# Context keys and values projected inside the self attention that runs before, and a bound's operations laid between quarters

### What does this kernel compute?

```python
# blocks 1 and 2 (block 2 also turns q and k by a rotary table, in self and in cross attention)
scores = einsum('bhqd,bhkd->bhqk', Q, K) / sqrt(8)
out = einsum('bhqk,bkhd->bqhd', softmax(scores), V)
# block 3, self attention: the same in windows of 64 tokens
# block 3, cross attention
k, v = split(ctx @ w_kv + b_kv)
scores = einsum('bqhd,bkhd->bhqk', q, k) / sqrt(8)
top_s, top_i = top_k(scores, 16)
out = sum(softmax(top_s) * v[top_i])
```

### What was edited?

`project_heads` for a cross attention now projects the queries only. The context keys (8 pieces per pair) and values (8 groups, 26 tiles per pair) are projected inside the self attention of the same block, between its steps: TensorE does one key piece after every second step and one value group after the others. In blocks 1 and 3 ScalarE writes the exact and high parts and VectorE copies the values; in block 2 VectorE does the rotary products, ScalarE the high part and the values. GpSimd does the subtractions (and the rotary addition), VectorE the middle part. The self attention's maxima go through two single PSUM banks, in turns with the value groups, in chunks of 512 scores for 1024, and its transposed scores keep to one pair of banks to the end. The self attention gets its own value and key part tiles. The key DMA for slot 0 starts in the self attention, those for the other slots at the start of the query projection. In the top-16 stage the three operations of a row's bound are laid behind the first three quarters of the next row, and phase A runs 3 quarters further ahead.

```diff
-    k_tokens = k_room[:, 0:HEADS * N].rearrange("p (h n) -> p h n", h=HEADS)
+    k_tokens = k_room[:, 3 * GROUP * CTX - HEADS * N:].rearrange("p (h n) -> p h n", h=HEADS)
...
-    rope_ctx = part(3072, [2, CTX])
+    rope_ctx = part(4096, [2, CTX])
+    self_k = shared[:, 7298:7298 + 3 * N // 2].bitcast(BF16).rearrange("p (i n) -> p i n", i=3)
+    self_values = part(8066, [2 * PAIR, VROW])
+    context_rest = [part(8738 + 512 * i, [512]) for i in range(2)]
...
-         rope_loaded, filled, picked) = [s.take() for _ in range(13)]
-        act_picked, dve_picked = s.take(), s.take()
+         filled, picked, act_picked, dve_picked) = [s.take() for _ in range(14)]
         q_jobs = PAIR if rope else 1
+        jobs = len(split_jobs)
         tokens_only = slots_filled is None
-        jobs_needed = 2 * q_jobs if tokens_only else q_jobs + 4
 
         picks = [(q_stack, q_parts, q_jobs, h) for h in range(HEADS)]
         if tokens_only:
-            picks += [(k_tokens, k_parts, 2 * q_jobs, h) for h in range(HEADS)]
+            picks += [(k_tokens, self_k, jobs, h) for h in range(HEADS)]
         if not rope:
             pick_banks = (6, 7, 2, 3)
         elif tokens_only:
             pick_banks = (6, 7, 0, 1)
         else:
-            pick_banks = (6, 7)
+            pick_banks = (6, 7, 4, 5)
...
-                    sp.wait_ge(lo_done, jobs_needed)
-                    for u in range(slots_filled):
+                    for u in range(1, slots_filled):
                         if u == 3:
                             sp.wait_ge(filled, 1)
                         load_key_parts(sp, u, slots_filled)
-                        if u == 1:
-                            copy_key_parts(sp, 0, slots_filled)
...
+                for i in range(len(picks)):
...
-    def attention(kind, v_bias):
+    def attention(kind, v_bias, context=None):
...
+        if context:
+            key_jobs, value_groups, w_v, rope = context
+            (p_ready, exact_done, hi_done, rest_done, mid_done, lo_done, turned, rotated, v_ready,
+             v_done) = [s.take() for _ in range(10)]
+            context_exact = [normed, tmp_a]
+        chunks = {"cross": 16, "self": 4, "window": 1}[kind]
         smalls = 4 if cross else 3
         keys_of = tile_rows if cross else (lambda t: P)
-        lead = {"cross": 21, "self": 6, "window": 4}[kind]
+        lead = {"cross": 21, "self": 12, "window": 4}[kind]
...
-            return 0 if n >= spare_from and n % 2 else 4
+            return 0 if n >= spare_from and n % 2 and not context else 4
...
+        turns = [("maxima", c) for c in range(lead)]
+        for n in range(steps):
+            turns += [("maxima", c) for c in range(first_chunk[n], first_chunk[n + 1])]
+            if context and n % 2 == 1 and n // 2 < len(value_groups):
+                turns.append(("values", n // 2))
+        turn_of = {kind_and_index: i for i, kind_and_index in enumerate(turns)}
...
+        def value_copy(i, k):
+            src, tile = value_groups[i][k]
+            rows, bank = src.shape[1], turn_of["values", i] % 2
+            dst = values[0:rows, tile, 0:HEADS * VH].rearrange("p (h c) -> p h c", c=VH)[:, :, 0:HD]
+            return dst, ps[0:rows, bank, k * D:(k + 1) * D].rearrange("p (h d) -> p h d", d=HD)
+
+        def add_turned(pool, c):
+            n = key_jobs[c][0].shape[1]
+            exact = context_exact[c % 2][:, 0:n]
+            pool.wait_ge(turned, 2 * (c + 1))
+            pool.tensor_tensor(exact, exact, tmp_b[:, 0:n], ALU.add).then_inc(rotated, 1)
...
+                if context:
+                    sp.wait_ge(lo_done, len(key_jobs) // PAIR)
+                    load_key_parts(sp, 0, 4)
+                    copy_key_parts(sp, 0, 4)
...
+                def wait_for_turn(at):
+
+                    if at >= 2:
+                        earlier, i = turns[at - 2]
+                        pe.wait_ge(max_done if earlier == "maxima" else v_done, i + 1)
 
                 def phase_a(n):
                     u, c = n // chunks, n % chunks
                     if cross and c == 0:
                         pe.wait_ge(k_copies[u % 4], 32 * (u // 4 + 1))
-                    if n >= 2:
+                    if cross and n >= 2:
                         pe.wait_ge(max_done, n - 1)
-                    bank = 2 * (n % 2)
+                    if not cross:
+                        wait_for_turn(turn_of["maxima", n])
+                    bank = 2 * (n % 2) if cross else turn_of["maxima", n] % 2
...
-                        for i in range(4):
-                            j, qt = (4 * c + i) // 2, i % 2
-                            mm = pe.matmul(ps[:, bank + i // 2, (i % 2) * TOK:(i % 2 + 1) * TOK],
-                                           query(SCORE_ROWS, u, j, qt * P, P), key(SCORE_ROWS, u, j, 0, TOK),
-                                           start=True, stop=True)
+                        for qt in range(2):
+                            mm = pe.matmul(ps[:, bank, qt * TOK:(qt + 1) * TOK], query(SCORE_ROWS, u, c, qt * P, P),
+                                           key(SCORE_ROWS, u, c, 0, TOK), start=True, stop=True)
...
+                def context_keys(c):
+                    src, wk, wr, b_, cos, sin, dst = key_jobs[c]
+                    n = src.shape[1]
+                    if rope:
+                        if c >= 1:
+                            pe.wait_ge(turned, 2 * c)
+                        pe.matmul(ps[:, 2, 0:n], wk, src, start=True, stop=True)
+                        pe.matmul(ps[:, 3, 0:n], wr, src, start=True, stop=True).then_inc(p_ready, 1)
+                    else:
+                        if c >= 2:
+                            pe.wait_ge(exact_done, 2 * (c - 1))
+                        pe.matmul(ps[:, 2 + c % 2, 0:n], wk, src, start=True, stop=True).then_inc(p_ready, 1)
+
+                def context_values(i):
+                    at = turn_of["values", i]
+                    wait_for_turn(at)
+                    for k, (src, tile) in enumerate(value_groups[i]):
+                        mm = pe.matmul(ps[0:src.shape[1], at % 2, k * D:(k + 1) * D], src, w_v, start=True, stop=True)
+                    mm.then_inc(v_ready, 1)
+
+                if context:
...
+                        if context and n % 2 == 1 and n // 2 < len(value_groups):
+                            context_values(n // 2)
+                    if context and n % 2 == 0 and n // 2 + 1 < len(key_jobs):
+                        context_keys(n // 2 + 1)
                     if n >= 2:
...
+                def rotate_keys(c):
+                    src, wk, wr, b, cos, sin, dst = key_jobs[c]
+                    n = src.shape[1]
+                    exact, turn_ = context_exact[c % 2][:, 0:n], tmp_b[:, 0:n]
+                    if c == 0:
+                        dve.wait_ge(rope_loaded, 16)
+                    dve.wait_ge(p_ready, c + 1)
+                    if c >= 2:
+                        dve.wait_ge(rest_done, c - 1)
+                    dve.tensor_tensor(exact, ps[:, 2, 0:n], cos, ALU.mult).then_inc(turned, 1)
+                    if c >= 1:
+                        dve.wait_ge(rotated, c)
+                    dve.tensor_tensor(turn_, ps[:, 3, 0:n], sin, ALU.mult).then_inc(turned, 1)
+
+                def middle_of_keys(c):
+                    n, dst = key_jobs[c][0].shape[1], key_jobs[c][-1]
+                    dve.wait_ge(rest_done, c + 1)
+                    dve.tensor_copy(dst[:, 1, :], context_rest[c % 2][:, 0:n]).then_inc(mid_done, 1)
...
+                    if context and rope and n % 2 == 1 and (n + 1) // 2 < len(key_jobs):
+                        rotate_keys((n + 1) // 2)
+                    if context and n >= 2 and n % 2 == 0 and n // 2 - 1 < len(key_jobs):
+                        middle_of_keys(n // 2 - 1)
+                    if context and not rope and n % 2 == 1 and n // 2 < len(value_groups):
+                        i = n // 2
+                        dve.wait_ge(v_ready, i + 1)
+                        for k in range(len(value_groups[i])):
+                            mm = dve.tensor_copy(*value_copy(i, k))
+                        mm.then_inc(v_done, 1)
...
+                def split_keys(c):
+                    src, wk, wr, b, cos, sin, dst = key_jobs[c]
+                    n = src.shape[1]
+                    exact = context_exact[c % 2][:, 0:n]
+                    if rope:
+                        act.wait_ge(rotated, c + 1)
+                        act.copy(dst[:, 0, :], exact).then_inc(hi_done, 1)
+                    else:
+                        act.wait_ge(p_ready, c + 1)
+                        if c >= 2:
+                            act.wait_ge(rest_done, c - 1)
+                        act.activation(exact, ps[:, 2 + c % 2, 0:n], ACT.Identity, bias=b).then_inc(exact_done, 1)
+                        act.activation(dst[:, 0, :], ps[:, 2 + c % 2, 0:n], ACT.Identity, bias=b).then_inc(exact_done, 1)
...
```

(122 more changed lines are left out.)

61 lines of the change are left out of this document (24 added, 37 removed).

### What did one profiled run look like?

One profiled execution on the slowest core, in us unless ns is written; L12 is line 12 of the kernel. 1 busy time (PEld: TensorE's weight loads), 2 busy tenths in 40 slices (PEclk: granted clock), 3 DMA queues, 4 the chain that ended last, 5 costly groups with the idle time before them and its releaser, 6 DMA issues. The chain is left out here.

```text
span 2476.6 us, 40103 instructions
## 1 busy us (share of the span) xinstructions
PE 2046.8 (83%) x14754; PEld 942.4 (38%) x14754; DVE 1643.3 (66%) x4707; ACT 1335.1 (54%) x2776; POOL 30.4 (1%) x13
## 2 busy tenths in 40 slices
PE   7987998877998767888778879988789986588887
PEld 5543344442444323333344434444324444233333
DVE  5265774658772479999533667737587633899994
ACT  1344576443765526778413436764337754277773
POOL 1000000000000000000000000000000000000000
PEclk9977899886997668999779779998879985688997
DMA  3002220013200020110010031100132000201000
GB/s 150 1 2 39 46 39 2 1 32 57 47 17 1 2 45 16 21 26 16 2 37 0 2 54 38 32 2 2 38 55 47 12 1 2 45 16 31 20 13 6
DMA packets 14330, 62.66 MB, mean 25 GB/s; under 512 B 5664, under 2 KB 5792, under 8 KB 11040
## 3 DMA queue, kind: packets, MB, share of 16 engines
q1 hardware_dynamic: 14112, 59.86, 11.8%
HBM read 14.47 MB, written 0.52 MB: 6 GB/s over the span
## 5 line engine op out<-in xcount | busy, mean ns | idle before, releaser
L960 DVE TENSOR_REDUCE maxima<-ps 128x1 f32<-128x801 f32 (+2 forms) x592 | 579.0, 1004 | 136.3 <-PE ps L840 115.2
L1045 ACT ACTIVATE shared<-ps 128x512 f32<-128x512 f32 (+1 forms) x960 | 520.6, 595 | 210.1 <-PE ps L889 208.6
L1245 DVE MAX8 ctx<-ps 128x8 f32<-128x100 f32 (+1 forms) x2048 | 359.7, 251 | 25.9 <-PE ps L1140 25.1
L907 PE MATMUL ps<-shared,values 128*32 128x256 f32 (+1 forms) x3840 | 313.8, 400 | 0.0
L1367 ACT ACTIVATE shared<-ps 128x512 f32<-128x512 f32 (+1 forms) x416 | 246.5, 599 | 90.6 <-PE ps L1176 72.4
L1140 PE MATMUL ps<-k_room,q_stack 96*128 96x400 bf16 (+1 forms) x512 | 184.8, 381 | 128.1 <-DVE ctx L1245 110.9
L889 PE MATMUL ps<-q_stack,k_room 99*128 99x256 bf16 (+1 forms) x1504 | 247.8, 291 | 4.5 <-DMA q_stack<-neg_rows 2.8
L840 PE MATMUL ps<-k_room,q_stack 96*128 96x512 bf16 (+2 forms) x768 | 220.6, 383 | 34.6 <-DMA k_room<-k_room 17.6
L1354 ACT ACTIVATE shared<-ps 128x512 bf16<-128x512 f32 (+1 forms) x348 | 207.9, 597 | 36.5 <-PE ps L1167 32.9
L889 PEld LDWEIGHTS ps<-q_stack,k_room 99*128 99x128 bf16 (+1 forms) x1504 | 116.2, 102 | 186.0 <-ACT shared L1045 112.9
L1167 PE MATMUL ps<-q_stack,k_room 99*128 99x256 bf16 (+1 forms) x832 | 171.5, 292 | 6.1 <-DVE shared L1316 5.8
(11 more groups left out here) (234 smaller groups left out, 2552.9 us busy)
## 6 DMA issues: line engine op xcount, KB each, us to landing
k_room<-k_room SPq DMA_DIRECT2D x80, 300.2 KB
k_room<-k_parts SPq DMA_DIRECT2D x120, 100.1 KB
weights<-in_weights SPq DMA_DIRECT2D x1, 5187.0 KB, 17.3
shared<-shared SPq DMA_DIRECT2D x16, 300.2 KB
ctx<-in_ctx SPq DMA_DIRECT2D x2, 1601.0 KB, 7.0
shared<-in_rope SPq DMA_DIRECT2D x2, 1601.0 KB, 6.5
q_stack<-neg_rows SPq DMA_DIRECT2D x192, 3.0 KB
shared<-k_parts SPq DMA_DIRECT2D x24, 100.1 KB
```

The source lines that it names most:

```text
L907: mm = pe.matmul(ps[32 * j:32 * j + 32, 6, 0:TOK], lhs, probs[n % 4][0:rows, j, :], start=(t == 0), stop=(t == tiles - 1))
L960: dve.tensor_reduce(dst, src, AX.X, ALU.max).then_inc(max_done, 1)
L1045: e = act.activation(probs[n % 4][0:rows, 2 * hp:2 * hp + 2, :], src, ACT.Exp, scale=SCALE)
L1245: m = dve.max(candidates[:, u % 2, r, at:at + 8], ps[:, n % 3, k:QUARTERS[quarter][1]:pieces])
```

### How fast was the old version?

| | us |
|---|---|
| time, median of 3 runs | 2475.59 (2473.92 to 2476.3) |
| the profiled execution, its own time | 2478.24 |
| its span | 2476.6 |
| TensorE busy | 2046.8 (83%) |
| VectorE busy | 1643.3 (66%) |
| ScalarE busy | 1335.1 (54%) |
| GpSimd busy | 30.4 (1%) |
| the query and token picks, 576 selection matmuls (L631) | 69.8 |
| the maxima by pieces of the top-16 stage, 2048 (L1245) | 359.7, with 25.9 of idle time before them |

### What did the forecast say?

Cross projections were bound by the keys' way through split and DMA, the top-16 stage by VectorE. Moving the context nets 32 us, the bounds 24, together 56 us: 2420 us, range 2380 to 2458.

### Faster or slower?

New time over old: 0.9703, so faster.

| | before | after |
|---|---|---|
| time, median of 4 runs each, us | 2475.95 (2473.92 to 2485.26) | 2405.16 (2397.32 to 2409.63) |
| ratio, 95% interval | | 0.9703 (0.9685 to 0.9722) |
| span of the profiled execution | 2476.6 | 2403.6 |
| mean granted TensorE clock | 0.848 | 0.865 |

A forecast was written before the change was run, and what follows sets the result against it.

The forecast's parts named there:

- The bound's waits: Top-16 stage: each bound holds VectorE about 0.7 us instead of 0.93; 28 us saved over 128 bounds, 24 kept.
- The time given back by the projections: Cross projection stages: with queries alone, about 16, 25 and 15 us less per pair in blocks 1, 2 and 3.
- the 25: Block 2's cross projection: about 25 us saved per pair, its stage running far longer because eight more pieces are rotated.
- The time taken by the self attentions: Self attentions taking in the context's keys and values: 12, 16 and 12 us more per pair in blocks 1, 2 and 3.
- the prediction's 13 us of added TensorE work: Block 1's self attention: some 13 us of context key and value work added, lengthening the stage by 12 us.
- The net: Context moved, per pair: 16 - 12, 25 - 16 and 15 - 12, or 16 us; 32 us for both pairs.
- The way to a slower kernel that the prediction named: Shared banks double self attention growth: 160 us against 112 saved, bounds give only 12, time 2512 us; slower had chance 0.06.

### Why the kernel became faster, and by more than was predicted

The kernel went from 2475.95 to 2405.16 us. The prediction was 2420 (range 2380 to 2458), a gain of 56 us for a measured 71.

**The main cause.** Two gains of about the same size that add up. With the bounds of the top-16 stage alone laid between the quarters, the kernel took 2452.18 us (ratio 0.9890), 27 us less. With the context's projections alone moved into the self attentions it took 2444.28 us (ratio 0.9857), 35 us less. About 9 of these 35 us are not the projections themselves but a rotary table that is loaded a stage earlier (below). The change also lets the score matmuls of the top-16 stage run three quarters further ahead; with that alone taken back, the changed kernel needed 4.4 and 7.0 us more in the two top-16 stages. The three together make 71 to 74 us, and the medians and the ratio give the change 71 and 74.

**The bound's waits: the mechanism held, and two errors of size nearly cancelled.** The prediction said that a bound holds VectorE for 0.93 us where its operations wait for one another, that they would take about 0.7 laid apart, and that 24 of the 28 us saved over 128 bounds would be kept. The parts take 0.64 us now. VectorE's timeline of the kernel before (start, us, line, operation), up to the next bound:

```profile
902.67 0.09 DVE L1260 MATCH_VALUE_LOAD ctx<-normed,ctx 128x8 f32 x1
902.75 0.28 DVE L1260 MATCH_REPLACE8 ctx<-normed,ctx 128x128 f32<-128x128 f32 x1
903.05 0.29 DVE L1262 MAX8 normed<-ctx 128x8 f32<-128x128 f32 x1
...
906.08 0.29 DVE L1258 MAX8 normed<-ctx 128x8 f32<-128x128 f32 x1
```

The spacing from one bound to the next in a row that waits for nothing else fell from 3.74 to 3.35 us, 0.39 each: 0.29 are the bound's own parts, and the maxima around it also run closer (16 of them filled about 2.81 us of a row before and 2.71 after). Over 64 bounds that is 25 us a stage, where the prediction had 14. But far less of it was kept than was said: with the bounds alone the stage shrank by 14 us, since VectorE's waits for TensorE's scores rose from 11.9 to 22.0 us. So the two stages gained 28 us together for the forecast 24, and that this is close is luck: the prediction had too little time freed and too large a share of it kept. The term that was missing is the lead, the number of quarters by which the score matmuls run ahead: the diff raises it from 10 to 13, the prediction gave it no price, and it turned 299.0 us of the stage into 294.6. In these two traces, which differ by the lead alone, VectorE is as busy (272.6 and 273.4 us of the stage), and its waits for the scores fell from 18.1 to 13.3 us. In all the two stages gave 37 us, 13 more than forecast; this is most of what the prediction fell short by.

The Trainium skill, page "VectorE: DVE Perf Modes", section "The DRAIN you can't avoid", measured eight copies with a semaphore after each and with one only at the end and found no difference, and its section "Rules for kernel authors" advises to lower the number of operations and not of semaphores. Here neither number was changed, only what stands between an operation and the one whose result it waits for, and these traces show a gain by that: the three operations, each from its start to the start of what follows, took 0.33, 0.38 and 0.22 us before, and 0.19, 0.26 and 0.19 after.

**The time given back by the projections: right for blocks 1 and 3, too small for block 2.** The prediction gave 16, 25 and 15 us a pair; the traces show 16.2, 36.0 and 16.8. The step that failed is the 25: it left 34 us for a query projection in block 2, and that lasts 22.9. Two things were missed. The larger is VectorE's own work: from its first rotary product to the first maximum of the cross attention it took 44 us, 33.6 of them busy with rotating and splitting the keys and copying the picks, and it takes 13 us without the keys. The other is a transfer that the prediction didn't price. Before, the rotary table of the context was loaded at the start of this projection, and VectorE waited for it; the changed kernel loads it a stage earlier, and VectorE waits there for TensorE's product only. First before, then after:

```profile
534.81 0.42 DVE L713 TENSOR_TENSOR shared<-ps,rope_tok 128x256 f32<-128x256 f32 x1 [6.90 <-DMA shared<-in_rope]
```

```profile
558.42 0.42 DVE L691 TENSOR_TENSOR shared<-ps,rope_tok 128x256 f32<-128x256 f32 x1 [2.40 <-PE ps L637]
```

That is a wait of 2.4 us for one of 6.9, or 4.5 us of the 36.0 in each pair, about 9 us of the whole gain, which has nothing to do with where the keys are projected. It is read from the traces; no run moved the table alone. The query projection of block 2 also has four PSUM banks for its picks where it had two, and no run separates that either.

**The time taken by the self attentions: mostly TensorE's work, as said, but not 12 us in each of blocks 1 and 3.** The prediction gave 12, 16 and 12 us for blocks 1, 2 and 3. They grew by 16.3, 19.9 and 10.0, and the token projection ahead of self attention 2, which no term covered, by 2.7 and 5.8. In that one VectorE now rotates the first piece of context keys before its first maximum, and waits for TensorE to have projected it. VectorE's timeline of the kernel after, pair 2:

```profile
1672.43 0.69 DVE L1048 TENSOR_TENSOR normed<-ps,shared 128x512 f32<-128x512 f32 x1 [2.39 <-PE ps L942]
1673.04 0.68 DVE L1051 TENSOR_TENSOR scratch<-ps,shared 128x512 f32<-128x512 f32 x1
1673.63 2.47 DVE L1001 TENSOR_REDUCE maxima<-ps 128x2 f32<-128x512 f32 x4
```

Those two lines and the longer wait make 2.6 us in either pair. The 3 us more of pair 2 stay open; with the context alone moved, the same stage took 37.1 us in both pairs.

Counted from the first maximum to the end of the stage in pair 1, TensorE's busy time grew by 13.3, 16.6 and 11.4 us in the three self attentions, and its idle time by 2.9 and 3.2 us, with 1.5 less in the third. So the prediction's 13 us of added TensorE work for block 1 was about right. The step that failed is that these 13 would cost 12, with a part of them in TensorE's gaps: the 7 us of idle time there became 10. Doing the context's value products twice, which gives other engines no work, shows what TensorE's time costs: in pair 1 TensorE was busy for 6.0, 7.3 and 3.5 us more and the stages were 5.9, 7.2 and 3.9 us longer, and the kernel took 35 us more. Taking on the small chunks and single banks without any work moved cost 1.1, 3.3 and 0 us, about what the idle time grew by in block 2 and less than half of it in block 1. In self attention 1 the groups of the moved products, from the kernel after (busy us, mean ns, then idle time before them), are:

```profile
L952 PE MATMUL ps<-weights,ctx 128*128 128x128 f32 (+1 forms) x52 | 8.5, 307 | 2.3 <-DVE maxima L1001 2.3
L946 PE MATMUL ps<-ctx,weights 128*128 128x512 f32 (+1 forms) x15 | 7.8, 601 | 0.0
```

Their 16.3 us (15.3 for the same products in the kernel before) overlap other matmuls in part, and the older matmuls became a little shorter at a granted clock of 0.89 for 0.80, so TensorE's busy time grew by less. Why they fill none of the gaps is not shown; a reading that fits is that in TensorE's fixed order each stands ahead of something that others wait for. Block 1's swap was worth next to nothing: its projection gave back 16.2 us and its self attention took 16.3. With block 1's context projected in its own stage again the kernel took 2411.62 us (ratio 0.9718 for 0.9703, intervals that overlap).

**Block 3: a smaller growth where the granted clock rose.** There the moved products are slower than in block 1, 9.8 and 9.2 us busy, and yet the stage grew by only 10 us. Busy times of self attention 3, first of the kernel before, then after; the columns are the window and its length, busy us (and instructions) of TensorE, its weight loads, VectorE, ScalarE and GpSimd, the granted TensorE clock, the DMA share and GB/s:

```profile
818.50:858.00 39.50, 26.79 (x380) 14.72 (x380) 14.41 (x58) 23.11 (x82) 0.00 (x0) 0.54 0.01 3
```

```profile
806.50:856.00 49.50, 38.23 (x446) 22.79 (x446) 22.68 (x91) 31.20 (x98) 14.36 (x16) 0.79 0.11 21
```

The granted clock of 0.54 is close to the lower level, 1.2 GHz, for nearly the whole stage; with the added products it is 0.79. The groups of matmuls that were there before add up to 30.3 us and now to 23.8, 6.5 us less. The transposed scores went from a mean of 247 to 220 ns, the weighted sums from 421 to 310:

```profile
L904 PE MATMUL ps<-shared,values 128*32 128x128 f32 x128 | 10.4, 421 | 0.0
L885 PE MATMUL ps<-q_stack,k_room 99*64 99x64 bf16 x128 | 7.5, 247 | 2.3 <-ACT shared L1041 2.2
```

```profile
L917 PE MATMUL ps<-shared 128*32 128x128 f32 x128 | 7.3, 310 | 0.0
L897 PE MATMUL ps<-q_stack,k_room 99*64 99x64 bf16 x128 | 6.7, 220 | 2.8 <-ACT shared L1129 2.7
```

Doing the value products twice went the same way. In block 1, where the clock stayed at 0.89 to 0.90, they cost 6.0 us; in block 3 the clock rose further, from 0.79 to 0.87, and they cost 3.9:

```profile
821.59:874.16 52.57, 41.70 (x498) 27.72 (x498) 22.44 (x91) 30.88 (x97) 14.39 (x16) 0.87 0.10 20
```

This agrees with the Trainium skill, page "TensorE: Matmul & The Clock Gate", section "What's actually happening", by which the throttled clock is the default and activity releases it. No run here held the clock apart from the work, so that the clock is why block 3 grew by 10 and not by 16 us is read from these rows and not tried by itself.

**Block 2 pays most: 36.0 us given back for 19.9 and 4.2 taken.** In its projection VectorE was the busiest engine once the rotary table had landed, 33.6 of 44 us for TensorE's 28.3, and in its self attention TensorE is, 53.0 of 62.5 us for VectorE's 37.7. The changed stage also hands three of the seven elementwise operations on a key piece to GpSimd (22.6 us busy in self attention 2), and GpSimd stands among none of the long waits of VectorE or ScalarE there. The Trainium skill, page "Perfetto Trace Analysis", section "Optimization Strategy", says that where the most-contended engine changes from regime to regime, interleaving the regimes may improve performance; block 2's trace agrees, even with the table's 4.5 us set aside. Block 1's trace shows the limit of it, 16.2 us for 16.3: in its projection no engine stood out (19.7, 19.4 and 17.6 of 30 us for TensorE, VectorE and ScalarE).

**The net.** For the context the prediction summed 16 us a pair (4, 9 and 3 for the three blocks); measured it is 18.5 (0, 12 and 7), of which 4.5 are the table. Too much was hoped for block 1 and too little for blocks 2 and 3, and in block 2 an error of 11 us on the saving and one of 8 us on the cost nearly cancel. That this sum came out close is luck in part. The way to a slower kernel that the prediction named, a growth of the self attentions of twice the forecast (160 us) by waits in the shared banks, did not occur: they and the token projection grew by 101 us in all, beside 138 us saved.

### What carries over to other kernels?

Work that is moved under another stage costs what it adds to that stage's own limiting engine, not nothing: here 6.0 us more of TensorE's time made a stage 5.9 us longer. So compare the engine that bounds each of the two stages first. In these three blocks the move paid where the two engines differed and where the host stage ran at a low granted TensorE clock, and not where neither held. On a VectorE that is the limit, put independent operations between those that wait for one another. And whatever a diff changes on the side is a term of the sum with a price of its own: here a lead of three quarters more was worth 4 to 7 us in each of two stages, and a table loaded a stage earlier about 4.5 us in each of two others.

### What did the runs show of the hardware?

- A chain of three small VectorE operations (128x128), each waiting for the last, took 0.93 us; the same operations with others between them took 0.64, and the maxima beside them were about 0.1 us a row quicker.
- More TensorE work raised the granted clock of a stage from 0.54 to 0.79 and made the matmuls already there up to 26% shorter (421 to 310 ns). Still more work raised it to 0.87.
- GpSimd's subtraction of 128x512 f32 took 1.12 us in self attention 1 where VectorE's had taken 0.69 us. VectorE's casts of 128x512 beside it still took 0.42 us, as before.
